# Cross attention: the maximum subtracted as a bias of sixteen exponentials in place of one pass on VectorE

## What was changed

VectorE's maximum is written with its sign turned, and its subtraction is gone. ScalarE does one exponential for each of 16 heads on 64 columns, with that head's number as bias; it reads the scores from PSUM, or from `prob` in the causal tiles. The scale 0.25 is put into the mask `blk` that the keys are multiplied with, and the constant for hidden scores is changed to match. TensorE's next scores wait for the exponentials (`cex`) in place of the subtraction.

```diff
+SCORE = 0.25
+HIDDEN = NEG
...
-            pool.memset(blk[:], 1.0).then_inc(c_pool, 1)
+            pool.memset(blk[:], SCORE).then_inc(c_pool, 1)
...
-                    pe.wait_ge(csub, freed(t) + 1)
+                    pe.wait_ge(cex, freed(t) + 1)
...
             def cexps_of(t, p, k):
-                act.wait_ge(csub, done(t))
-                act.activation(prob[:, p], prob[:, p], ACT.Exp, scale=0.25).then_inc(cex, 1)
+                act.wait_ge(cmx, done(t))
+                if not is_causal(t):
+                    act.wait_ge(ctp, freed(t))
+                for h in range(HEADS):
+                    own = slice(h * SK, (h + 1) * SK)
+                    ins = act.activation(prob[:, p, own], prob[:, p, own] if is_causal(t) else ps[:, h * SK // 512, h * SK % 512:h * SK % 512 + SK], ACT.Exp,
+                                         bias=hneg[:, p, h:h + 1])
+                ins.then_inc(cex, 1)
...
-                dve.tensor_reduce(hmax[:, p], scored(t, p), AX.X, ALU.max).then_inc(cmx, 1)
-
-            def sub_max(t, p, k):
+                dve.tensor_reduce(hneg[:, p], scored(t, p), AX.X, ALU.max, negate=True).then_inc(cmx, 1)
+
+            def late_norm1(t, p, k):
                 if isinstance(t, int) and t == 1:
                     norm1(NT - 1, (NT - 1) % 2, (NT - 1) // 2)
-                if not (isinstance(t, int) and t == 0):
-                    sub_max_of(t, p, k)
-
-            def sub_max_of(t, p, k):
-                dve.wait_ge(cmx, done(t))
-                dve.wait_ge(ctp, freed(t))
-                dve.tensor_tensor(prob[:, p].rearrange(heads, k=SK), scored(t, p),
-                                  hmax[:, p].unsqueeze(2).broadcast_to([P, HEADS, SK]), ALU.subtract).then_inc(csub, 1)
```

More of the change, by code:

```diff
@@ L41 @@
 NEG = -10000.0
-HIDDEN = NEG * 4.0
+SCORE = 0.25
+HIDDEN = NEG
 POOL_SETUP = 30
@@ L241, in decoder_layer @@
         rinv = sbe("rinv", [P, 2])
-        hmax = sbe("hmax", [P, 2, HEADS])
+        hneg = sbe("hneg", [P, 2, HEADS])
         hinv = sbe("hinv", [P, 2, HEADS])
@@ L365, in decoder_layer @@
         cq_ps = count("cq_ps"); cqc = count("cqc"); cs_ps = count("cs_ps"); first_ok = sem("first_ok"); causal_ok = sem("causal_ok")
-        cmx = count("cmx"); csub = count("csub"); cex = count("cex"); ctp = count("ctp"); ctpa = count("ctpa"); cpca = count("cpca"); cpc = count("cpc"); co_ps = count("co_ps")
+        cmx = count("cmx"); cex = count("cex"); ctp = count("ctp"); ctpa = count("ctpa"); cpca = count("cpca"); cpc = count("cpc"); co_ps = count("co_ps")
         cinv = count("cinv"); co = count("co"); cot = count("cot"); coca = count("coca"); coc = count("coc")
@@ L1075, in up_early @@
                     if t == 0:
-                        pe.wait_ge(csub, done(NT - 1))
+                        pe.wait_ge(cex, done(NT - 1))
                     elif t == 1:
@@ L1699, in last_finish @@
                     head_max_of(0, 0, 0)
-                    sub_max_of(0, 0, 0)
                 finish(t, p, k)
@@ L1791, in _ @@
             order = [(3, head_inv), (4, logits_out), (3, head_norm), (4, largest), (4, norm2), (4, without_top), (4, chosen_mask),
-                     (1, head_max), (1, sub_max), (4, rows_of), (3, stats2), (4, chosen_rows),
+                     (1, head_max), (4, rows_of), (3, stats2), (4, chosen_rows),
                      (3, aggr2), (4, slots), (4, indices), (4, share_sum), (4, all_shares)]
             ramp = [(3, head_inv), (4, logits_out), (3, head_norm), (1, first_scores), (4, largest), (4, norm2), (4, without_top), (4, chosen_mask),
-                    (1, head_max), (1, sub_max), (4, rows_of), (3, stats2), (4, chosen_rows),
+                    (1, head_max), (1, late_norm1), (4, rows_of), (3, stats2), (4, chosen_rows),
                     (3, aggr2), (4, slots), (4, indices), (4, share_sum), (4, all_shares)]
```

## The computation

```python
def _L0_xattn_ref(query, key, value, mask, Wq, Wk, Wv, Wo):
    # NUM_HEADS = 16, D_K = 16, Sq = 1024, Sk = 64, NEG = -10000.0
    Q = proj(query, Wq, Sq)
    K = proj(key, Wk, Sk)
    V = proj(value, Wv, Sk)
    scores = jnp.einsum('bhqd,bhkd->bhqk', Q, K) / jnp.sqrt(jnp.float32(D_K))
    pad = mask[:, None, None, :]
    scores = jnp.where(pad == 0, NEG, scores)
    causal = jnp.tril(jnp.ones((Sq, Sk), dtype=bool))
    scores = jnp.where(causal, scores, NEG)
    probs = jax.nn.softmax(scores, axis=-1)
    out = jnp.einsum('bhqk,bhkd->bhqd', probs, V)
    out = out.transpose(0, 2, 1, 3).reshape(B, Sq, D_MODEL)
    return out @ Wo.T
```

## Baseline

| | |
|---|---|
| median of 3 runs | 579.35 us (577.99 to 580.18) |
| the profiled execution's own time | 580.2 us |
| its span in the profile | 578.4 us |
| TensorE busy (PE) | 542.6 us, 94% |
| VectorE busy (DVE) | 394.9 us, 68% |
| ScalarE busy (ACT) | 321.6 us, 56% |
| GpSimd busy (POOL) | 276.6 us, 48% |

### Its profile

One profiled execution on the slowest core, in us unless ns is written; L12 is line 12 of the kernel. 1 busy time (PEld: TensorE's weight loads), 2 busy tenths in 40 slices (PEclk: granted clock), 3 DMA queues, 4 the chain that ended last, 5 costly groups with the idle time before them and its releaser, 6 DMA issues.

```text
span 578.4 us, 14238 instructions
## 1 busy us (share of the span) xinstructions
PE 542.6 (94%) x4048; PEld 503.1 (87%) x4048; DVE 394.9 (68%) x866; ACT 321.6 (56%) x658; POOL 276.6 (48%) x287
## 2 busy tenths in 40 slices
PE   6999999999998989989699999999999999999774
PEld 5988998888987878878587999999999999999662
DVE  2636656555567767677343698788888888888655
ACT  2424333333344545555265668778777778787505
POOL 6651011111112666656646445676566667667613
PEclk9999999999998999999989999999999999999979
DMA  8699999990000232324758999999999999998495
GB/s 267 231 385 385 386 385 386 385 328 0 1 1 5 79 119 83 118 82 138 269 186 242 272 255 252 272 267 243 269 270 257 263 258 256 257 268 203 41 274 177
DMA packets 91558, 127.49 MB, mean 220 GB/s; under 512 B 6708, under 2 KB 62708, under 8 KB 91528
## 3 DMA queue, kind: packets, MB, share of 16 engines
q1 hardware_dynamic: 76328, 107.23, 55.6%
q0 software_dynamic: 14304, 19.67, 17.2%
q10 hardware_dynamic: 896, 0.23, 0.2%
HBM read 62.59 MB, written 64.52 MB: 220 GB/s over the span
## 4 chain that ended last, share of the span: by engine, by line
PE 81%; DVE 5%; issue 5%; DMA 4%; another core or an unknown queue 2%; ACT 2%; POOL 0%; DVEq 0%; ACTq 0%; POOLq 0%; SPq 0%
PE ps L395 17%; PE ps L397 17%; PE ps L396 17%; PE ps L975 3%; PE ps L902 3%; PE ps L1097 2%; PE ps L1083 2%; PE ps L1164 2%; PE ps L938 2%; DMA expert_sum<-yb,home_row 2%; PE ps L1220 2%; PE ps L959 2%; PE ps L967 2%; PE ps L1026 2%
## 5 line engine op out<-in xcount | busy, mean ns | idle before, releaser
L709 POOL DMA_INDIRECT expert_sum<-yb,home_row x76 | 149.4, 1965 | 89.0 <-DVE home_row L1930 67.6
L395 PE MATMUL ps<-gT_h,w_h 128*128 128x256 f32 x288 | 84.0, 292 | 1.3 <-issue 1.3
L395 PE MATMUL ps<-w_h,h_h 128*128 128x256 f32 x288 | 81.7, 284 | 0.8 <-DVE h_l L1916 0.7
L396 PE MATMUL ps<-w_l,h_h 128*128 128x256 f32 x288 | 81.3, 282 | 0.0
L397 PE MATMUL ps<-gT_h,w_l 128*128 128x256 f32 x288 | 80.9, 281 | 0.0
L396 PE MATMUL ps<-gT_l,w_h 128*128 128x256 f32 x288 | 80.8, 280 | 0.0
L397 PE MATMUL ps<-w_h,h_l 128*128 128x256 f32 x288 | 80.7, 280 | 0.0
L655 POOL DMA_INDIRECT expert_rows<-x_all,idx x64 | 63.8, 997 | 29.7 <-issue 21.0
L1916 DVE TENSOR_TENSOR h_l<-hf,h_h 128x1024 fp32r<-128x1024 f32 x35 | 42.9, 1225 | 28.9 <-ACT h_h L1494 20.6
L1487 ACT ACTIVATE hf<-ps,b1s 128x256 f32<-128x256 f32 x140 | 55.0, 485 | 8.8 <-PE ps L397 8.5
L635 POOL TENSOR_SCALAR ve<-mv 128x1 f32<-128x1 f32 x16 | 3.5, 218 | 111.4 <-DVE mv L1653 111.4
(11 more groups left out here) (300 smaller groups left out, 1414.9 us busy)
## 6 DMA issues: line engine op xcount, KB each, us to landing
expert_rows<-zeros SPq DMA_DIRECT2D x32, 1152.0 KB, 14.4
w1f<-in_L_ffn_w SPq DMA_DIRECT2D x40, 512.0 KB
w2f<-in_L_ffn_w SPq DMA_DIRECT2D x40, 512.0 KB
xg<-expert_rows SPq DMA_DIRECT2D x40, 288.0 KB
expert_sum<-zeros SPq DMA_DIRECT2D x10, 256.0 KB, 9.8
x_all<-in_x SPq DMA_DIRECT2D x8, 256.0 KB, 7.2
expert_sum<-x_all SPq DMA_DIRECT2D x8, 256.0 KB
total<-expert_sum SPq DMA_DIRECT2D x4, 512.0 KB, 6.9
```

The source lines that it names most:

```text
L395: pe.matmul(o, ah, bh, start=first, stop=False)
L396: pe.matmul(o, ah, bl, start=False, stop=False)
L709: pool.indirect_dma_start(out=sums[p], out_offset=bass.IndirectOffsetOnAxis(ap=home_row1[:, t, c:c + 1] if early else home_row[:, p, c:c + ...
```

## Measured

Run time went up by 1.5%.

| | before | changed |
|---|---|---|
| median, first series (10 runs each) | 580.26 us (577.93 to 585.6) | 590.34 us (587.34 to 597.73) |
| ratio | | 1.0148, 95% interval 1.0107 to 1.0189 |
| median, second series (19 and 4 runs) | 576.66 us | 589.32 us |
| ratio | | 1.0273, 95% interval 1.0197 to 1.0348 |
| span of the profile | 578.4 us | 584.7 us |

The kernel is slower by 1.5% in one series of runs and by 2.7% in another, each with its own runs of the kernel before. Executions over 1.5% slower than the fastest of the same kernel are left out of the ratios but not of the medians, whose quotients are 1.017 and 1.022, and the first profile of the changed kernel, with a span of 594.6 us, was of such a one and is not read here.

What follows compares the result with a forecast made beforehand. The prediction took cross attention's ring, grown to 7.8 us and above TensorE's 7.0, as the bound. 6 to 7 us for 14 tiles plus about 4 for the others gave +10.5 us, 590 us, range 582 to 603.

Steps and rivals of the forecast that it cites:

- Sixteen exponentials take 3.2 to 4.1 us for a tile: ScalarE in cross attention: starts 0.19 to 0.25 us apart, 0.3 for the last, about 3.6 us in place of 1.06.
- The ring of query copy, scores, maximum, exponentials and next query copy: Cross attention, through TensorE, VectorE and ScalarE: one turn grows from 6.4 to 7.8 us, above TensorE's 7.0 us.
- Steady tiles cost 6 to 7 us: Cross attention, 14 tiles: 7.8 us against 7.4 adds 0.4 to 0.5 us each, 6 to 7 us.
- The first two tiles, the two causal ones behind them and the last add about 4 us: Cross attention's first two tiles, causal tiles and last tile: about 4 us on top of the 14 tiles' loss.
- The later release of the score banks costs nothing: Score bank in cross attention: freed later, but the query copy behind it in ScalarE's order already enforces that; no added time.
- The experts behind give nothing back: Expert stage behind cross attention: it is full, so none of the lost time is recovered there.
- The other way it might have gone: Cross attention: operations 0.19 us apart or less, ring under 7.0, TensorE's waits partly closed, about 576 us; faster by over 0.5%: 0.08.
- The sum of 10.5 us: Whole kernel: the forecast slowdown from all terms together, +10.5 us to 590 us; slower: 0.80.

## Afterwards

### Why the prediction was right in its sum, and where its terms were off

The main cause of the slowdown is ScalarE's time for the exponentials of a tile, 3.37 us for sixteen in place of 1.06 us for one, on the path that TensorE waits for. It is shown by shortening it while everything else of the change stays, the missing subtraction too: with one exponential for a tile the kernel took 576.66 us, the same as the kernel before in that series; with eight (2.18 us for a tile) 579.7 us; with sixteen 589.32 us.

- **Sixteen exponentials take 3.2 to 4.1 us for a tile, about 3.6.** Right: 3.37 us from PSUM, 3.92 from SBUF in the two causal tiles. The prediction had taken the distance from one start to the next from four longer operations in a row. The Trainium skill, page "ScalarE: Activation LUTs", section "What ACT_TABLE_LOAD costs", has about 280 ns + 0.833 ns a column for an operation with such a bias, and an overlap of about 93 ns between neighbours. An estimate by that page is 15 x 0.24 + 0.33 = 3.93 us; the causal tiles agree, at 3.92, and the others, from PSUM, took less.
- **The ring of query copy, scores, maximum, exponentials and next query copy grows from 6.4 to 7.8 us and passes TensorE's 7.0 us of work.** Right in the mechanism: from tile 4 on TensorE waits for the query copy eleven times, 8.2 us in all. The score matmuls of neighbouring tiles start 7.80 us apart, and 7.94 us in the kernel with tiles 4 to 15 alone changed. How close the first number came is in part luck, as the steps before took 7.51 us and not 7.0: neither the ring of 6.4 us nor TensorE's work accounts for the whole step.
- **Steady tiles cost 6 to 7 us.** Mis-sized: 3.2 us over eleven steps. The prediction compared 7.8 with 7.4, an average that contains the short steps of the first tiles, and counted 14 tiles; the steps it meant took 7.51 us before, and there are eleven. With only tiles 4 to 15 changed, the steps took 4.8 us more than before in the trace, and the kernel took 579.49 us beside 576.66, 1.0054 times before.
- **The first two tiles, the two causal ones behind them and the last add about 4 us.** Mis-sized the other way: from tile 0 to tile 4 33.6 us in place of 27.6, so 6.1. With only tiles 0 to 3 changed the kernel took 586.69 us beside 577.32, 1.0159 times before: a quarter of the tiles and three quarters of the loss.
- **The later release of the score banks costs nothing, since the query copy stands behind the exponentials.** Wrong for the first tiles, and this is the step that failed. The list for ScalarE's first steps has the query copy ahead of the exponentials, so the copy does not hold the scores back; the banks do. The scores of tiles 1 and 2 waited 1.82 and 3.08 us for the exponentials, and had not waited before. The banks come free late because the exponentials are long: with eight for a tile the two waits were 0.60 and 1.86 us, and with one the first was gone and the second 0.81 us. With the scores of tiles 0 and 1 copied to SBUF by VectorE and the banks free from then on, waits of 1.9 us stood ahead of the transposes and tile 4 started only 2.1 us earlier; but the copy also made the exponentials end 1.8 us later, so what the late release costs by itself stays open.
- **The experts behind give nothing back.** Half right. The expert stage behind VectorE's copy of its table took 270.5 us before and 269.6 after. But the stretch between the last scores and the table fell from 39.2 to 36.0 us. Part of it may be a granted clock of 0.83 in the kernel before at 288 to 298 us, where the changed kernel had 1.00 throughout 279 to 315 us. The stretch measured 34.4 to 35.9 us in the other kernels with sixteen exponentials in tiles 4 to 15, 35.7 with eight, 37.4 with one, and 38.5 with those tiles as before: it is shorter in each kernel whose VectorE does not subtract there. Whether that or the clock shortens it was not isolated.
- **The other way it might have gone: the lighter VectorE closes TensorE's waits, down to 576 us.** It does not: without the subtraction and with one exponential the ratio to the kernel before is 0.9999 (0.9964 to 1.0034). In the kernel before VectorE had 61.4 us of work in the 82 us from tile 4 to tile 15, and TensorE 76.0, which fits a pass that was off the path.

The sum of 10.5 us was met, by 10.1 us between the medians of the first series, and that is in part luck, since one term was too large and another too small. By the timings of the two halves the steady tiles cost 0.54%, 3.1 us (1.0 to 5.2), where 6 to 7 were forecast, and the first four tiles 1.59%, 9.2 us (4.9 to 13.5), where about 4 were forecast with the last one. In the second series the same pair differed by 12.7 us, and the ratio of the first series, 1.0148, makes 8.6 us. In the two traces the difference is 6.3 us; runs of one kernel scatter by more than a half per cent, and a single pair of traces sizes a stretch only that well.

### What to carry to other kernels

Moving a broadcast subtraction into the bias of the activation saves a pass only if one bias serves the whole operation; cut by groups, each group pays for an operation of its own. Here that was 3.37 / 16 = 0.21 us for 64 columns; by an estimate from one operation of 1024 columns (1057 ns) and one of 256 (383 ns), a column takes 0.88 ns and 64 of them 0.06 us, about a quarter. Before trading, add up the ring that the longer engine stands in, and do it separately for the first tiles, where the order of the stages differs: here a quarter of the tiles brought three quarters of the loss. Ask first whether the engine to be relieved sets the step at all: here it was idle for a quarter of the steady stretch, and its relief was worth nothing that could be measured.

### What the runs showed of the hardware that was not expected

Operations of 64 columns with a bias follow each other faster when they read PSUM than when they read SBUF: 3.37 against 3.92 us for sixteen, so about 0.04 us for each. The same two tiles show it too: the exponentials of tiles 0 and 1 took 3.38 us from PSUM, and 3.92 to 3.93 us when VectorE had copied their scores to SBUF.

TensorE's clock fell in the first tiles of both kernels. In the changed kernel the scores of tile 2 began after an idle 3.08 us and ran at the lower of its two levels, 1.2 GHz, for most of 175 to 179 us (granted clock 0.57): the eight matmuls of line 960 took 1.80 us and the transposes behind 1.71, where those of tile 1 took 1.05 and 1.04:

```profile
166.22 1.05 PE L960 MATMUL ps<-kb,cq 64*128 64x256 f32 x8
...
167.48 1.04 PE L968 MATMUL ps<-ident,prob 128*128 128x128 f32 x8
...
175.23 1.80 PE L960 MATMUL ps<-kb,cq 64*128 64x256 f32 x8
...
177.44 1.71 PE L968 MATMUL ps<-ident,prob 128*128 128x128 f32 x8
```

That costs 0.75 + 0.67 = 1.4 us there, but between these two traces it adds nothing to the 6.1 us that the first tiles lose. The kernel before had such a stretch at 180 to 183.5 us (granted clock 0.51), after an idle 1.17 us; two matmuls of line 1019 took 1.25 us there and 0.70 at the full clock:

```profile
180.51 1.25 PE L1019 MATMUL ps<-woT,oT 128*128 128x272 f32 x2
...
249.21 0.70 PE L1019 MATMUL ps<-woT,oT 128*128 128x272 f32 x2
```

From tile 0 to tile 4 the mean granted clock was 0.94 before and 0.95 changed. An estimate from these is 27.6 x 0.06 = 1.7 us and 33.6 x 0.05 = 1.7 us: the same in both. The clock of this stretch differs between executions, 0.86 in the profile with only tiles 0 to 3 changed and 1.00 in the one with one exponential for a tile, and how much of the whole loss it adds on average was not measured by itself.
